# One pipeline from attention to routing, wider padded V rows, running expert counts and routed rows that carry their own base

### What is the reference?

```python
# tokeniser: scan over the increments v of a path
e = [v]; e[k] = outer(e[k-1], v) / (k+1)
new[k] = levels[k] + e[k] + sum_i outer(levels[i], e[k-1-i])        # k = 0..3
h = concat(new) @ W.T + b
# attention on x = layernorm(h): 8 heads, 16 keys and values, one unit
q = bn(x @ Wq + bq); k = softmax(x @ Wk + bk, over t); v = bn(x @ Wv + bv)
lam_c = einsum('bukt,buvt->bkv', k, v)
lam_p = relu(conv3x3(v, Wpos))                                      # over (value, time)
h = h + reshape(einsum(q, lam_c) + einsum(q, lam_p)) @ Wout + bout
# feed-forward on xf = layernorm(h)
wts, idx = top_k(xf @ gate_w.T, 1); wts = softmax(wts)              # one expert, weight 1
y = expert_idx: (silu(xf @ w1.T) * (xf @ w3.T)) @ w2.T
h = h + y + gelu(xf @ sw1.T) @ sw2.T
```

### Which lines change?

- Signatures: INC is split into two f32r parts and summed along the path by two long products (`third_sum`) into rows, to which TOP is added before one set of transposes; the tail's products go from three to two; q and v for the statistics are transposed from QS. While it runs, the first weights of the experts are loaded and split, h with the output bias goes to DRAM (`h_rows`), and all 270 tiles of 128 rows of `routed` are filled with empty rows, 9 tiles at a time.
- Middle: attention and shared branch are one block of 18 steps. Padded V stands in DRAM as six shifted copies (three high, three low), and an IM load reads 18 of its rows in one transfer; there are four loads a group, onto partitions 0 to 35 and 64 to 99. The products P all stay fp32 and are summed into 32 output rows at a time. Each group's scatters of rows are issued at two places of a step. Expert choices and counts are kept for four tiles at a time, each expert having a region of 4096 rows of `routed`, so that a row's place is known before the last token is.
- Experts: a routed row carries its id and its base, so the gather of base is gone; steps are unrolled.

```diff
-    v_pad = nc.dram_tensor("v_pad", [2, NB, VB], f32, kind="Internal").ap()
-    pat_q = nc.dram_tensor("pat_q", [2, S, F], f32, kind="Internal").ap()
-    x_rows = nc.dram_tensor("x_rows", [N, ROW], f32, kind="Internal").ap()
-    routed = nc.dram_tensor("routed", [SLOTS * 128, ROW], f32, kind="Internal").ap()
-    base = nc.dram_tensor("base", [N, F], f32, kind="Internal").ap()
+    v_pad = nc.dram_tensor("v_pad", [NB, VROWS, 6 * SP], f32, kind="Internal").ap()
+    pat_q = nc.dram_tensor("pat_q", [2, 64, F], f32, kind="Internal").ap()
+    h_rows = nc.dram_tensor("h_rows", [N, ROW - IDC], f32, kind="Internal").ap()
+    routed = nc.dram_tensor("routed", [FILL * FILLS * 128, ROW], f32, kind="Internal").ap()
...
@@ signatures, sync @@
-                    sp.dma_start(q_raw[bass.ds(t * TOK, TOK), :], QS[:, u, 0:F]).then_inc(qs_stored[u], 16)
-                    sp.dma_start(k_raw[bass.ds(t * TOK, TOK), :], QS[:, u, F:F + DK]).then_inc(qs_stored[u], 16)
-                    sp.dma_start(v_raw[bass.ds(t * TOK, TOK), :], QS[:, u, F + DK:QKV]).then_inc(qs_stored[u], 16)
-                if on(k - 3, 0, NT):
-                    load_q(k - 3, k)
+                    sp.dma_start(v_raw[bass.ds(t * TOK, TOK), :], QS[:, u, F + DK:QKV]).then_inc(qs_stored[u], 16)
+                    sp.dma_start(k_raw[bass.ds(t * TOK, TOK), :], QS[:, u, F:F + DK]).then_inc(qs_stored[u], 16)
+                    sp.dma_start(q_raw[bass.ds(t * TOK, TOK), :], QS[:, u, 0:F]).then_inc(qs_stored[u], 16)
+                    sp.wait_ge(hb_ready, t + 1)
+                    sp.dma_start(h_rows[bass.ds(t * TOK, TOK), HC - IDC:ROW - IDC], HB[:, u]).then_inc(h_stored[u], 16)
+                    if on(k - 2, 0, FILLS):
+                        sp.dma_start(routed[bass.ds(t * FILL * 128, FILL * 128), :].rearrange("(t p) c -> p t c", p=128),
+                                     nobody[:].unsqueeze(1).broadcast_to([128, FILL, ROW])).then_inc(rows_set, 16)
+            def load_w1(j, u):
+                n = (j - 2) * 2 + u
+                sp.wait_ge(w1_lo, n + 1)
+                sp.dma_start(WRW[:, u], w13[:, bass.ds(j - 2, 1), I * u:I * u + I].rearrange("p e i -> p (e i)")).then_inc(w1_in[u], 16)
...
@@ signatures, gpsimd @@
+            def top(t, u):
+                wait_from_one(pool, a3_ready, t - 1)
+                pool.tensor_tensor(
+                    TOP[:, u].rearrange("p (a b) -> p a b", b=C),
+                    A2T[:, bass.ds(t, 1)].rearrange("p t a b -> p (t a b)").unsqueeze(2).broadcast_to([TOK, C2, C]),
+                    Vhalf[:, bass.ds(t, 1)].broadcast_to([TOK, C2, C]), ALU.mult).then_inc(top_ready, 1)
+            def inc_low(t):
+                pool.wait_ge(inch_ready, t + 1)
+                pool.wait_ge(s3_done, t)
+                pool.wait_ge(incl_ready, t)
+                pool.tensor_tensor(INCl[:], INC[:], INCh[:].bitcast(f32), ALU.subtract).then_inc(incl_ready, 1)
+                    pool.tensor_tensor(HB[:, 1 - u], H[:, 1 - u], boutb[:], ALU.add).then_inc(hb_ready, 1)
...
@@ signatures, vector @@
-                    dve.tensor_tensor(AS[:], psA, AS[:], ALU.add).then_inc(as_ready, 1)
+            def third_level(t, u):
+                dve.wait_ge(s3_done, t + 1)
+                dve.wait_ge(top_ready, t + 1)
+                wait_from_one(dve, tt_done, t)
+                dve.tensor_tensor(A3[:], psS3, TOP[:, u], ALU.add).then_inc(a3_ready, 1)
+            def low_rows(t, u):
+                dve.wait_ge(ah_ready, 2 * t + 1)
+                dve.tensor_tensor(Al[:, u], psT, Ah[:, u].bitcast(f32), ALU.subtract).then_inc(al_ready, 1)
+                dve.wait_ge(ah_ready, 2 * t + 2)
+                for lo, hi, c in ((64, 128, 0), (96, 96 + C, 1)):
+                    dve.tensor_tensor(AT[lo:hi, u, c], psB[lo:hi, c], AT[lo:hi, u, c].bitcast(f32), ALU.subtract).then_inc(al_ready, 1)
...
@@ signatures, tensor @@
-            def half(k, u, h, done):
-                for n, (a, w) in enumerate(((Ah, Wh), (Ah, Wl), (Al, Wh))):
-                    if n == 2:
-                        pe.wait_ge(al_ready, k + 1)
-                    for c in range(NCH + 1):
-                        rows = 128 if c < NCH else TAIL
-                        ins = pe.matmul(psU[u][h].rearrange("p d o -> p (d o)"), a[0:rows, u, c], w[0:rows, c, h],
-                                        start=(n == 0 and c == 0), stop=(n == 2 and c == NCH))
-                ins.then_inc(done, 1)
-                    pe.matmul(psQKV, XT[:, u], wqkv_s[:], start=True, stop=True)
-                    pe.matmul(psQT, wqkv_s[:, 0:F], XT[:, u], start=True, stop=True)
-                    pe.matmul(psVT, wqkv_s[:, F + DK:QKV], XT[:, u], start=True, stop=True).then_inc(qkv_done, 1)
-                    for c in range(NCH):
-                        ins = pe.transpose(psT[:, c], TOP[:, w, 128 * c:128 * c + 128], ident_t)
-                    ins.then_inc(tt_done, 1)
-                    pe.wait_ge(inc_ready, k + 2)
-                    pe.wait_ge(ax_ready, k + 2)
-                    for c in range(NCH):
-                        pe.matmul(psA[:, c], INC[:, w, 128 * c:128 * c + 128], before, start=True, stop=True)
-                    if on(k - 1, 0, NT):
-                        pe.wait_ge(h_ready, k)
-                    pe.transpose(psB, AXs[:, w], ident_t).then_inc(at_done, 1)
+            def third_sum(t):
+                pe.wait_ge(incl_ready, t + 1)
+                wait_from_one(pe, a3_ready, t)
+                pe.matmul(psS3, BFh[:], INCh[:], start=True, stop=False)
+                pe.matmul(psS3, BFh[:], INCl[:], start=False, stop=True).then_inc(s3_done, 1)
+            def turn_rows(t, u):
+                pe.wait_ge(a3_ready, t + 1)
+                wait_from_one(pe, al_ready, 3 * t)
+                for c in range(NCH):
+                    ins = pe.transpose(psT[:, c], A3[:, 128 * c:128 * c + 128], ident_t)
+                ins.then_inc(tt_done, 1)
+                pe.wait_ge(ax_ready, 3 * t + 3)
+                pe.transpose(psB[:, 0], AXs[:, u, 0:128], ident_t)
+                pe.transpose(psB[:, 1], AXs[:, u, C2:C2 + 128], ident_t).then_inc(at_done, 1)
+            def half(k, u, h, done):
+                out = psU[h].rearrange("p d o -> p (d o)")
+                high_high = [(Ah[:, u, c], Wh[:, c, h]) for c in range(NCH)]
+                high_low = [(Ah[:, u, c], Wl[:, c, h]) for c in range(NCH)]
+                low_high = [(Al[:, u, c], Wh[:, c, h]) for c in range(NCH)]
+                tails = [(AT[:, u, 0], WT[:, 0, h]), (AT[0:96 + C, u, 1], WT[0:96 + C, 1, h])]
+                opening = isinstance(k, int) and k == 0 and h == 0
+                turn = high_high + low_high + tails[:1] + high_low + tails[1:] if opening else high_high + high_low + low_high + tails
...
+                    ins = pe.matmul(out, a, w, start=(n == 0), stop=(n == len(turn) - 1))
+                ins.then_inc(done, 1)
+                    pe.matmul(psQKV, XT[:, u], wqkv_s[:], start=True, stop=True).then_inc(qkv_done, 1)
+                    pe.transpose(psQT, QS[:, u, 0:F], ident_t)
+                    pe.transpose(psVT, QS[:, u, F + DK:QKV], ident_t).then_inc(qt_done, 1)
...
@@ middle (attention and shared before), loads of V and sync @@
-                for c in range(4):
-                    src = v_pad[c % 2, bass.ds(t * GB, GB), :]
-                    sp.dma_start(IM[9 * c:9 * c + 9, u].bitcast(f32),
-                                 bass.AP(src.tensor, src.offset, [[SP, 3], [1, 3], [1, RUN]])).then_inc(im_in[u], 16)
+        def load_im(eng, g, cs=range(2)):
+            for c in cs:
+                for hb in range(2):
+                    src = v_pad[g * GB + 2 * hb]
+                    eng.dma_start(IM[64 * hb + 18 * c:64 * hb + 18 * c + 18, g % 2].bitcast(f32),
+                                  bass.AP(src.tensor, src.offset, [[SP, 18], [6 * SP, VROWS + DK], [1, SP]])).then_inc(im_in[g % 2], 16)
...
@@ middle, gpsimd @@
-                pool.indirect_dma_start(routed, bass.IndirectOffsetOnAxis(POS[:, t:t + 1], 0), RB[:, q % 3, t % 8], None).then_inc(scattered[q], 16)
+            def scatter(g, t):
+                pool.wait_ge(pos_ready, g // 2 + 1)
+                pool.wait_ge(bs_ready, g + 1)
+                pool.indirect_dma_start(routed, bass.IndirectOffsetOnAxis(POS[:, 2 * g + t:2 * g + t + 1], 0),
+                                        R[:, g % RB, t], None).then_inc(scattered[g % RB], 16)
+                if on(f, 0, NG):
+                    for h in range(2):
+                        hs = slice(2 * h, 2 * h + 2)
+                        pool.wait_ge(gh_ready, 2 * f + h + 1)
+                        pool.wait_ge(gf_ready, 2 * f + h + 1)
+                        pool.tensor_tensor(Gl[:, hs], GF[:, hs], Gh[:, hs].bitcast(f32), ALU.subtract).then_inc(gl_ready, 1)
+                    pool.wait_ge(ls_ready, k + 1)
+                    wait_from_one(pool, yc_done, k - 1)
```

(217 more changed lines are left out.)

1488 lines of the change are left out of this document (632 added, 856 removed).

### What does the profiler show before the change?

The page is one execution under the profiler, slowest core; times in us unless marked ns, Lnnn a source line. Parts: engine busy times, 40 slices in busy tenths (PEclk is TensorE's granted clock), DMA queues, the critical chain, the costliest instruction groups (busy, mean ns, idle before and its releaser), DMA issues. The chain is left out here.

```text
span 856.8 us, 14895 instructions
## 1 busy us (share of the span) xinstructions
PE 735.9 (86%) x3950; PEld 598.7 (70%) x3951; DVE 542.9 (63%) x1395; ACT 273.2 (32%) x586; POOL 294.7 (34%) x366
## 2 busy tenths in 40 slices
PE   2799999999999999529999999997656969988882
PEld 1587777777777778327878777776655957877772
DVE  8777777666777777536866757854724846655551
ACT  3122222222222222023443434433414834434340
POOL 5210100010011010015655646633473025666663
PEclk9999999999999999756998989999666979999996
DMA  9100000000000000221121112110642531112110
GB/s 294 30 11 15 14 14 14 14 14 14 14 17 14 17 14 14 60 75 67 55 69 58 64 57 67 64 48 19 177 123 77 160 86 43 49 50 54 50 33 8
DMA packets 55995, 45.71 MB, mean 53 GB/s; under 512 B 23848, under 2 KB 50450, under 8 KB 55394
## 3 DMA queue, kind: packets, MB, share of 16 engines
q1 hardware_dynamic: 51778, 38.60, 16.5%
q0 software_dynamic: 4192, 6.81, 2.8%
HBM read 31.57 MB, written 14.78 MB: 54 GB/s over the span
## 5 line engine op out<-in xcount | busy, mean ns | idle before, releaser
L304 POOL TENSOR_TENSOR TOP<-A2T,Vhalf 126x512 f32 (+1 forms) x32 | 36.1, 1129 | 257.0 <-PE PS L530 254.4
L674 POOL TENSOR_TENSOR Pl<-PF,Ph 128x512 fp32r<-128x512 f32 x64 | 80.8, 1282 | 53.2 <-ACT Ph L740 53.1
L493 PE MATMUL PS<-Wh,Ah 128*126 128x512 f32 (+1 forms) x320 | 89.7, 410 | 5.3 <-issue 3.0
L493 PE MATMUL PS<-Wh,Al 128*126 128x512 f32 (+1 forms) x320 | 85.5, 397 | 0.0
L842 DVE SCALAR_TENSOR_TENSOR P<-PS,QN 128x512 f32<-128x512 f32 x64 | 43.8, 685 | 65.3 <-PE PS L937 62.0
L493 PE MATMUL PS<-Wl,Ah 128*126 128x512 f32 (+1 forms) x320 | 84.9, 395 | 0.0
L395 DVE SCALAR_TENSOR_TENSOR Z<-PS,Vt,Z 126x128 f32<-126x128 f32 x224 | 78.3, 350 | 7.2 <-PE PS L493 0.4
L944 PE MATMUL PS<-P,K 128*128 128x256 f32 x256 | 72.3, 432 | 0.0
L493 PEld LDWEIGHTS PS<-Wh,Al 128*126 128x126 f32 (+1 forms) x320 | 59.9, 187 | 15.1
L493 PEld LDWEIGHTS PS<-Wl,Ah 128*126 128x126 f32 (+1 forms) x320 | 59.8, 187 | 14.5
L328 ACT ACTIVATE AS<-PS 128x504 f32<-128x504 f32 x32 | 18.9, 591 | 151.7 <-PE PS L522 151.7
(11 more groups left out here) (226 smaller groups left out, 1728.2 us busy)
## 6 DMA issues: line engine op xcount, KB each, us to landing
IM<-v_pad SPq DMA_DIRECT2D x64, 164.2 KB
WR<-in_w SPq DMA_DIRECT2D x8, 512.0 KB
routed<-nobody SPq DMA_DIRECT2D x1, 2574.0 KB, 14.7
XS<-routed SPq DMA_DIRECT2D x39, 66.0 KB
x_rows<-XR SPq DMA_DIRECT2D x16, 129.9 KB
WR<-in_w SPq DMA_DIRECT2D x8, 256.0 KB
q_raw<-QS SPq DMA_DIRECT2D x32, 63.0 KB
QR<-q_raw SPq DMA_DIRECT2D x32, 63.0 KB, 1.9
```

Of the source, the lines that this page charges most:

```text
L304: pool.tensor_tensor(TOP[:, 1 - u].rearrange("p (a b) -> p a b", b=C), A2T[:, bass.ds(t, 1)].rearrange("p t a b -> p (t a b)").unsqueeze(2 ...
L493: ins = pe.matmul(psU[u][h].rearrange("p d o -> p (d o)"), a[0:rows, u, c], w[0:rows, c, h], start=(n == 0 and c == 0), stop=(n == 2 and c ...
L674: pool.tensor_tensor(Pl[:, u, b], PF[:, b], Ph[:, u, b].bitcast(f32), ALU.subtract).then_inc(pl_ready, 1)
```

### How fast was the old version?

| | before |
|---|---|
| time, median of 3 runs | 864.36 us (857.69 to 867.46) |
| span of the profiled execution | 856.8 us |
| TensorE busy | 735.9 us (86%) |
| VectorE busy | 542.9 us (63%) |
| ScalarE busy | 273.2 us (32%) |
| GpSimd busy | 294.7 us (34%) |
| DMA moved | 45.71 MB in 55995 packets |

### Did it help?

The kernel now needs 21.0% less time.

The changed kernel takes 680.13 us (median of 5 runs, 672.23 to 681.28) against 864.36 us (5 runs, 857.69 to 868.1): ratio 0.7897, 95% interval 0.7836 to 0.7958. The profiled execution of it spans 670.3 us. Executions of one kernel fall into a faster and a slower state: ratios and intervals compare the faster ones alone, and the state of a single run is not known.

A forecast was written before the change was run, and what follows sets the result against it. TensorE was taken as the limit in signatures and experts, waits as much of the middle. 864 - 26 (signatures) - 79 (middle) - 10 (experts) - 5 (start) = 744 us, range 695 to 795.

The forecast's parts named there:

- the price of the middle stage: Attention plus shared branch: 18 steps of 13.5 us, 243 us; with start and routing tables 271 us for 350, 79 us gained.
- the experts' slot: Experts, 157 us for 39 tiles: without the gather of base and with unrolled steps, 0.25 us a tile gained.
- the signature tile: Signature stage, a tile of about 10 us: fewer fp32 products against two long f32r matmuls and transposes, 0.8 us gained.
- Cheaper only if neighbours in different columns of the array overlap: Attention's P products, 72.3 us, become with Ph and Pl 16 fp32 ones of 32 output rows; condition for any gain.
- waits, not work: Shared stage, TensorE busy 66 of 90 us at clock 0.75: a common pipeline can hide much of it.
- the start: Start of the middle stage, where TensorE nearly stood still before: 22 us of the 271 us forecast.
- the tables and the wait for the first routed rows: Routing tables, counted within the middle's 271 us: 6 us.
- Signatures, 26 us forecast: Signature stage, limited by TensorE: 0.8 us a tile gained, 26 us in all.
- Filler rows off the path: Signature stage: 36 MB of filler rows written meanwhile cost nothing, the DMA queues being 7% busy there.
- Experts, 10 us forecast: Expert stage, GpSimd's gather and scatter (39.9 and 40.6 us) at its end: dropping the gather and unrolling gains 10 us.
- The start of the kernel: Kernel start, ahead of the signatures: some 5 us gained.
- The other side: Middle: no overlap of narrow products, ScalarE function changes, serial chain: 20 us a step, with filler writes 875 us; slower 0.02.

### Why was the prediction wrong?

The forecast was 744 us, 120 us below before; the kernel came 184 us below, at 680 us. The direction and the order of the parts held; every gain was set too small, and one cost too. The step that failed most is the price of the middle stage: 13.5 us a step for 18 steps, 243 us, where 11.3 us a step and 202.9 us were measured, 40 us less. Then come the experts' slot, priced 0.25 us shorter where 0.57 us were measured, and the signature tile, 0.8 us where 1.7 us were measured.

**The main cause.** TensorE bounds the middle stage, and the change took work and waits away from it there. Attention and shared branch lasted 308.5 us before and 202.9 us after, 105.6 of the 186.5 us between the two profiles. First, the sums over keys of P, the products of q with the convolution, at full clock and for a group of four paths: 5.55 us a group before, 2.1 us after, 3.4 us x 16 groups = 55 us. Added up over the whole stages, from the start of each product to the start of the next with waits left out and at the clock that each stretch had, they took 104 us before and 36 us after, 68 us less. With only these sums put back to 128 output rows, all in fp32 and so 7.1 us a group, the kernel took 730.1 us, and its middle stage 261.3 us with TensorE busy 254.1. Second, the shared branch as a stage of its own was 95.5 us long with TensorE busy 70.1 us at a granted clock of 0.75; in the common stage its 28 products a group follow each other at 0.117 us at full clock, 52 us in all, and added up at the clock they had, 64 us: 31 us less. Third, and not in the forecast, the convolution's eight products a group, which now read 36 rows on partitions 0 to 35 and on 64 to 99 in turn, took 39 us before and 29 us after, added up in the same way (0.28 and 0.20 us each at full clock). The rest of the stage's TensorE work and waits grew by some 4 us. Only the sums were put back in a run of their own; the parts of the shared branch and of the convolution are read from the two traces, and why the convolution's products follow each other more closely is not shown. Two neighbours of the shared branch in the changed kernel:

```profile
506.09 0.28 PE L1218 MATMUL PS<-S,Gh 128*126 128x256 f32 x1
506.21 0.28 PE L1218 MATMUL PS<-S,Gl 128*126 128x256 f32 x1
```

**"Cheaper only if neighbours in different columns of the array overlap."** The forecast saw this condition and took 13.5 us a step without deciding it. They do overlap: eight fp32 products with 32 output rows each take 1.07 us together, and eight with 128 rows, measured in their place, 3.65 us. The factor is 3.4. The Trainium skill, page "TensorE: Matmul & The Clock Gate", section "Measured speedup vs the span model", gives 2.38 times for three column tiles beside each other. This trace agrees in kind: four column positions gave 3.4. The step came out at 11.3 us (202.9 / 18), not 13.5.

**Middle as "waits, not work".** The forecast read the shared stage, in which TensorE was busy 66 of 90 us, as waits that a common pipeline hides. The hiding is real, but it ends where TensorE is full: 190.3 of 202.9 us busy. One term inside was close, the start (22 forecast, 19.5 measured); the tables and the wait for the first routed rows were 13.2 us where 6 were forecast, a cost of 7 us too low. In sum 108 us were gained from the end of the signatures to the first expert transpose, where 79 were forecast (of 350 us before, which measured 343.7 by these cuts).

**Signatures, 26 us forecast, 39.5 us measured.** The mechanism was right: with two more path-sum products a tile, the next stage began 14.4 us later, so TensorE sets the tile. The size of the tile's gain was off. TensorE's timeline in the kernel before, the sum over INC two tiles earlier, then one tile from its first half of weight products to its second:

```profile
265.37 1.06 PE L527 MATMUL PS<-K,INC 126*128 126x126 f32 x8
...
280.35 0.33 PE L537 MATMUL PS<-K,XN 126*128 126x126 f32 x1
280.56 1.39 PE L493 MATMUL PS<-Wh,Ah 128*126 128x512 f32 x5
...
284.14 0.44 PE L511 MATMUL PS<-wqkv_s,XT 128*126 128x160 f32 x2
...
285.04 0.48 PE L517 MATMUL PS<-Z,K 126*126 126x128 f32 x2
285.37 0.59 PE L522 MATMUL PS<-K,TOP 126*128 126x126 f32 x4
285.80 1.06 PE L527 MATMUL PS<-K,INC 126*128 126x126 f32 x8
286.69 0.27 PE L530 MATMUL PS<-K,AXs 126*73 126x126 f32 x1
286.72 1.39 PE L493 MATMUL PS<-Wh,Ah 128*126 128x512 f32 x5
```

and in the changed kernel, its sum two tiles earlier, then the two stretches between halves:

```profile
259.84 0.40 PE L642 MATMUL PS<-INCh,BFh 126*126 126x512 f32 x1
...
276.80 0.40 PE L642 MATMUL PS<-INCh,BFh 126*126 126x512 f32 x1
277.04 0.39 PE L643 MATMUL PS<-INCl,BFh 126*126 126x512 f32 x1
277.27 0.27 PE L713 MATMUL PS<-K,QS 126*128 126x126 f32 x1
...
277.51 1.18 PE L674 MATMUL PS<-Wh,Ah 128*126 128x512 f32 x4
...
280.85 0.38 PE L694 MATMUL PS<-Z,K 126*126 126x128 f32 x2
281.07 0.59 PE L649 MATMUL PS<-K,A 126*128 126x126 f32 x4
281.50 0.27 PE L652 MATMUL PS<-K,AXs 126*128 126x126 f32 x1
...
281.71 0.44 PE L702 MATMUL PS<-wqkv_s,XT 128*126 128x160 f32 x2
281.88 1.20 PE L674 MATMUL PS<-Wh,Ah 128*126 128x512 f32 x4
```

Two tiles take 20.43 us before and 16.96 us after, 1.7 us less a tile. From start to start, the products for q, k and v with their statistics took 0.27 + 0.31 + 0.32 = 0.90 us before, and the transpose of XN with the wait behind it 0.21 and 0.57 us in turn, 0.39 us on average; after, the product takes 0.17 and three transposes 0.24 us, 0.41 us in all. INC fell from 0.89 to 0.47 us, Z from 0.33 to 0.22 us, and two tail products, one less in each half of the weight products, saved 0.48 us; AXs costs 0.21 us instead of 0.03. That is 0.88 + 0.42 + 0.11 + 0.48 - 0.18 = 1.71 us a tile. Over the last 27 of the 32 tiles this saved 46.2 us; the first tiles and the end of the stage took 6.7 us longer than before, which leaves 39.5. The forecast counted 0.8 us: it named only one of the two fp32 statistics products as gone, where both became transposes, and neither the wait behind XN nor Z.

**Filler rows off the path.** This held: with the DMA queues at a share of 0.50 where they had 0.07, TensorE is busy 279.2 of 289.8 us in the signatures.

**Experts, 10 us forecast, 31.4 us measured (21.7 from the first slot's transpose to the last one's, 5.4 from there to the last product, 4.3 behind it).** The forecast named gather and scatter on GpSimd but priced their removal at 0.25 us a slot, loops included. The slot fell by 0.57 us. With a gather of the same count put back into the changed kernel it took 696.2 us, 16 more, and the slot 3.35 us instead of 2.89; with the gather taken out of the kernel before, that one took 0.969 of its time and its slot 3.12 us instead of 3.46. Before, VectorE's add waited 42.5 us in 130 us for earlier stores, its product GX came late behind it, and the up-projection waited for GX: TensorE stood still 12.1 us between 710 and 830 us, nearly all of it ahead of up-projections. After, TensorE is busy 105.0 of 105.0 us between 550 and 655 us. So the gather is worth 0.34 to 0.46 us of the slot's 0.57; the other 0.11 to 0.23 us go with the id copies and the loops together, and were not split further. The start of the kernel, 5 us forecast, gave 7.5.

**The other side.** Narrow products that don't overlap, together with a serial chain and ScalarE's function changes that stretch a step to 20 us, were named as the way to 875 us. With products as long as that in place the kernel still took only 730 us, a step of 14.5 us (261.3 / 18): TensorE waited 7.2 us in the whole stage, so no such chain held it, and the granted clock was 0.96. That price was too high, in the part of the chain above all.

### What carries over to other kernels?

Where a stage is bound by TensorE, price each product by the distance from its start to the next one in the trace, not by its span: spans overlap, and a mean over a line hides what a product of another shape costs. Products that fill a quarter of the output rows are worth a change of layout when neighbours can take the other quarters. An indirect DMA per step on GpSimd may lengthen the step though GpSimd has idle time: before pricing its removal at its own span's share, look at which engines wait for the other transfers of that queue.

### What did the runs show of the hardware?

Here a kernel got slower when TensorE work was taken out of it, with the granted clock. With 24 of 28 shared products a group left out, and Gelu and the low parts on half the elements, the middle stage had a granted clock of 0.55, at 0.50 in long stretches, and lasted 226.6 instead of 202.9 us; with 80 us of TensorE work added it had 0.96. The lower level stayed even where the records show TensorE busy without a gap: from 440 to 465 us of the run with less work, 25.0 of 25.0 us busy at 0.50; in the changed kernel, from 327 to 350 us, 22.3 of 23.0 us. The Trainium skill, page "TensorE: Matmul & The Clock Gate", section "What's actually happening", says the gate goes by how busy TensorE has been recently. The order of these runs (0.55, 0.89, 0.96 by growing work) agrees, but the busy time of the records does not tell the level: it is 93, 94 and 97% of the stage. The run with less work is a single one, and what set its clock is not shown.

The same middle stage also differed from one profile to another: 202.9 us at a clock of 0.89 in the changed kernel, 209.6 us at 0.86 in the kernel with two more path-sum products, which change only the stage ahead of it. Differences of that size between single profiles are therefore not read as an effect of a change here, and the 58 us of the wide sums are uncertain by as much.
